# The last key's probabilities turned on VectorE, and squared keys in two rounded passes, in a fused perceiver layer

## The chip, the cores and the metric

The kernel runs on one core of a Trainium2 chip. The metric is the device time of one execution in microseconds (us); lower is better. Each time given is the median of the runs made, and the profile is one further execution with its own time.

## The reference

The layer updates x (32 batches of 32 tokens, width 512, 16 heads of 32) in three residual steps, each behind a layer norm, all in fp32.

```python
x = x + xattn(layernorm(x), ctx, ...)     # ctx: 32 batches of 257 keys
x = x + attn(layernorm(x), ...)
x = x + ffn(layernorm(x), ...)

def xattn(query, key, value, mask, Wq, bq, Wk, bk, Wv, bv, Wo, bo, rel_emb):
    q, k, v = ...                         # projections, 16 heads of 32
    scores = einsum('bhtd,bhsd->bhts', q, k) * scale + relative_bias
    weights = softmax(where(mask, scores, -inf))
    return einsum('bhts,bhsd->bhtd', weights, v) @ Wo.T + bo

def attn(x, q_weight, v_weight, out_w, out_b):
    q = einsum('tbm,mhd->tbhd', x, q_weight)
    q_sq = einsum('tbhd,tbhd->tbh', q, q)
    squared_dist = q_sq[:, None] + q_sq[None, :] - 2 * einsum('tbhd,sbhd->tsbh', q, q)
    weights = softmax(-squared_dist * inv_sqrt_d)
    ...                                   # weights on the tokens, then projections

def ffn(x, w_gate, w_up, w_down):         # integer weights / 127, hidden 1536
    return (silu(x @ wg.T) * (x @ wu.T)) @ wd.T
```

Two details matter here. The cross attention has 257 keys, one more than two tiles of 128, so each batch has a last key by itself, called the tail below. And in the second step the keys are the queries: the term of the query's own square is the same for all keys of a softmax and drops out, the square of the key does not, so each logit is the product less half the key's square (scaled afterwards).

## The kernel before, in words

The program is written by hand: each of the engines (TensorE `pe`, VectorE `dve`, ScalarE `act`, GpSimd `pool`, SyncE `sp`, which issues most DMAs) has its own instruction list, and they meet only through semaphores. The order on each engine is the order of its list.

**Block 1, cross attention.** Batches go in 16 pairs (`NPAIR`). On TensorE, `step(p, par)` computes the scores of pair p while it makes the keys and the values of pair q = p + 1: scores of the first batch, key group 0, scores of the second batch, key group 1, `attend(p - 1)`, key groups 2 and 3, four tiles of values. Every key and value product runs as three passes of a high and a low part (`mm3`, line 491) in the rounded format F32R, 48 matmuls of 128x512 each for keys and values.

`attend` takes the probabilities of the pair before. `tail_share` (line 546) multiplies the diagonal `ptdiag` of the tail's probabilities with columns of a block mask, 16 fp32 matmuls, so that each of the 32 rows of a head holds that head's tail probability; `heads` (line 554) multiplies the values with the turned probabilities `PT`, 64 fp32 matmuls. An fp32 matmul shows as two instructions in the profile. Both write bank 4.

VectorE's `step(p)` adds bias and mask (1205), takes the maxima (1210), and after ScalarE's exponentials divides (`norm`, 1214 and 1217) and turns the probabilities in 32x32 blocks (`probs_turned`, 1227), one batch after the other. In between come `out_move` of the pair before (1238 and 1245: the tail's share, from PSUM, times the tail's value, then added to the heads' result), `scan` of the feed-forward weights (1253), and `tail_diag` (1232). ScalarE's `step` evicts the four key groups and runs the exponentials between them: the second half of the second batch's come after key group 2. SyncE's `move_probs` copies `turned` into `PT` in 16 DMAs a pair. GpSimd's `step` makes the mask, copies queries and the tail's keys, then in `bias_made` (427) waits for `p_turned`, adds masks and relative bias for the next pair, and in `split_ctx` (399) makes the low part of the context after that, for which TensorE's next keys wait (`cx_lo`).

The last pair turns its probabilities on TensorE and uses `tail_diag` and `tail_share` on bank 0.

**Block 2, attention on the tokens themselves.** Eight tiles of 128 tokens. TensorE turns the queries (`turn_q2`), ScalarE copies them and squares them (`sq`), VectorE sums the squares by head (`squares`, 1335, into `qsq`), GpSimd puts the queries on a block diagonal `q2bd` (474) and the sums on a diagonal `dq` (479). `logits2` (751 and 755) starts a bank with one fp32 matmul of `halfneg`, minus a half on the blocks, and `dq`, then adds 16 products of the queries. VectorE and ScalarE do the softmax, ScalarE spreads the turned probabilities (`pbd`, 1033), TensorE applies them (`attend2`, 767) and projects (`project2`, 779), and VectorE adds the result (`block2_out`, 1341). The loop's order on TensorE is `attend2(i)`, `turn_q2(4 + i)` while i < 4, `logits2(i + 2)`, `project2(i)`. The first two logits stand ahead of the loop, between query projections.

**Block 3, the feed-forward**, runs from about 576 us to the end and is not touched.

Of the kernel before, what the change touches and what calls it, by code (L numbers as in the profile page):

```python
# [21 lines left out]
def perceiver_kernel(  # L22
# [29 lines left out]
    with ExitStack() as keep:  # L52
# [18 lines left out]
        def sem(name):  # L71
# [8 lines left out]
        halfneg = R.put("halfneg", [P, P])  # L80
# [29 lines left out]
        turned = R.put("turned", [P, 4, 2, 2, HG, T])  # L110
        p_at = R.at = kt_at + 4 * G * TOK + 128
        Pn = R.put("Pn", [P, 2, HG, S])
        PT = R.put("PT", [P, G, 2, 2, HG, T])
# [51 lines left out]
        dq = R.put("dq", [P, 2, H, Q32])  # L165
        zT = R.put("zT", [P, G, P])
        R = Region(small_at)
        qsq = R.put("qsq", [P, NT, H])
        m2, s2, rs2 = (R.put(n, [P, H]) for n in ("m2", "s2", "rs2"))
        oT2 = oT[:].rearrange("p g t b -> p g (t b)")  # L170
# [40 lines left out]
            sem(n) for n in ("pt_filled", "pt_made", "ptdiag_made", "o_filled", "otail_made", "o_moved"))  # L211
        p_turned, pt_in, pt_last = sem("p_turned"), sem("pt_in"), sem("pt_last")
# [44 lines left out]
        def _(sp):  # L257
# [6 lines left out]
            def move_probs(p):  # L264

                wait_alone(sp, p_turned, 2 * p + 2)
                if not (isinstance(p, int) and p == 0):
                    wait_alone(sp, o_filled, p)
                for kq in range(4):
                    for g in range(G):  # L270
                        sp.dma_start(PT[kq * Q32:(kq + 1) * Q32, g], turned[g * Q32:(g + 1) * Q32, kq]).then_inc(pt_in, 16)

# [89 lines left out]
        def _(pool):  # L362
# [93 lines left out]
            pool.wait_ge(ptdiag_made, NPAIR)  # L456
# [7 lines left out]
            for i in range(NT):  # L464
# [7 lines left out]
                for r in range(HG):  # L472
# [6 lines left out]
                pool.tensor_tensor(dq[:, i % 2], qsq[:, i, :].unsqueeze(2).to_broadcast([P, H, Q32]),  # L479
                                   eye32[:].unsqueeze(1).to_broadcast([P, H, Q32]), ALU.mult).then_inc(dq_made, 1)  # L480
# [7 lines left out]
        def _(pe):  # L488
# [70 lines left out]
            def attend(p, par, biased):  # L559
                pe.wait_ge(ptdiag_made, p + 1)  # L560
# [4 lines left out]
                tail_share(bank[4])  # L565
# [125 lines left out]
            pe.wait_ge(ptdiag_made, NPAIR)  # L691
# [53 lines left out]
            def logits2(i):  # L745
                pe.wait_ge(dq_made, i + 1)
                pe.wait_ge(q2bd_made, i + 1)
                if i >= 2:
                    pe.wait_ge(l2_made, i - 1)
                L = bank[i % 2]  # L750
                pe.matmul(L[:], halfneg[:], dq[:, i % 2].rearrange("p h s -> p (h s)"), start=True, stop=False,  # L751
                          skip_group_check=True)
# [364 lines left out]
        def _(dve):  # L1117
# [107 lines left out]
            def probs_turned(p, b):  # L1225
                dve.wait_ge(norm_done, 2 * p + b + 1)
                dve.transpose(turned[:, :, :, b].rearrange("p q c r t -> p r c q t"),  # L1227
# [28 lines left out]
            def step(p, first=False):  # L1256
# [8 lines left out]
                if not first:  # L1265
                    out_move(p - 1, p)
                scan(p)
                norm(p, 1)
                tail_diag(p)
                probs_turned(p, 1)  # L1270

            dve.wait_ge(vt_made, 1)
# [215 lines left out]
```

## Time and profile before

| | |
|---|---|
| time, median of 3 runs | 722.55 us (722.12 to 722.57) |
| the profiled execution's own time | 722.39 us |
| its span, first to last instruction | 720.6 us |
| TensorE, matmuls busy | 701.3 us (97%) |
| VectorE, ScalarE, GpSimd busy | 406.3, 328.9, 247.0 us |
| granted clock of TensorE, mean | 0.999 |
| cross-attention loop, `tail_share` on TensorE | 512 instructions, 10.5 us busy |
| block 2, `halfneg` on TensorE | 16 instructions, 8.5 us busy |

Times are microseconds unless marked ns. PE is TensorE's matmuls, PEld its weight loads, DVE VectorE, ACT ScalarE, POOL GpSimd, SPq SyncE's queue. Matmuls are pipelined, so a line's busy time counts overlaps once, and a group's mean of one instruction is longer than its share of the busy time. Busy engines need not set the time: the chain of waits, followed back from the last instruction, tells which work did. Idle time of an engine off that chain costs nothing.

### The profile page before, as it was taken

The page shows a single profiled execution, that of the slowest core. Times are in us where ns is not written, and L with a number is a line of the kernel's source. Part 1 is how long each engine was busy: PE and PEld are TensorE (multiplying, and loading weights), DVE is VectorE, ACT ScalarE, POOL GpSimd, SP SyncE. Part 2 cuts the span into 40 slices and gives each one's busy share as a digit, 9 for nine tenths or more (in the row PEclk, how much of TensorE's full clock was granted, in tenths as well). Part 3 has the DMA queues.
Part 4 walks back from the last instruction along what each step waited for, and adds up shares of the span by engine and source line. Part 5 has one row for each costly group of instructions (what it writes and reads, how often), then busy time and mean ns, then how long its engine had stood idle before and what let it go on. Part 6 is the DMA issues. An engine that isn't in the chain of part 4 may idle for free.

```text
span 720.6 us, 17184 instructions
## 1 busy us (share of the span) xinstructions
PE 701.3 (97%) x6777; PEld 530.1 (74%) x6777; DVE 406.3 (56%) x800; ACT 328.9 (46%) x643; POOL 247.0 (34%) x195
## 2 busy tenths in 40 slices
PE   8999999999999999999999999899999899999996
PEld 7887787777778778777777877447655478888885
DVE  5735447337535634744554465475487876666564
ACT  5435345435336444543543443312566755554551
POOL 2721642652563364256236427101874000000000
PEclk9999999999999999999999999999999999999999
DMA  8440523433442442343335264000020044446431
GB/s 330 166 176 5 152 77 115 121 86 110 112 120 91 118 129 76 112 117 98 109 99 153 72 228 130 5 2 0 1 89 2 29 114 141 140 134 203 147 115 60
DMA packets 29479, 77.20 MB, mean 107 GB/s; under 512 B 6016, under 2 KB 8704, under 8 KB 26368
## 3 DMA queue, kind: packets, MB, share of 16 engines
q1 hardware_dynamic: 28720, 74.55, 34.0%
q10 hardware_dynamic: 720, 2.10, 0.8%
q8 instruction: 29, 0.48, 0.3%
q14 instruction: 10, 0.08, 0.0%
HBM read 58.80 MB, written 2.10 MB: 85 GB/s over the span
## 4 chain that ended last, share of the span: by engine, by line
PE 89%; DVE 4%; ACT 3%; issue 1%; POOL 1%; DMA 1%; DVEq 0%; POOLq 0%; ACTq 0%
PE bank L491 68%; PE bank L719 4%; PE bank L779 4%; PE bank L529 3%; PE bank L554 3%; PE bank L546 1%; PE bank L767 1%; PE bank L755 1%; PE bank L751 1%; DVE xres L1146 1%; POOL ctxT L399 1%; ACT pbd L1033 1%; PE bank L670 1%; DMA wk_s<-in_wk 1%; PE bank L641 1%
## 5 line engine op out<-in xcount | busy, mean ns | idle before, releaser
L491 PE MATMUL bank<-ctxT,wkT 128*128 128x512 f32 x768 | 188.0, 397 | 0.5 <-POOL ctxT L399 0.2
L491 PE MATMUL bank<-wvT,ctxT 128*128 128x512 f32 x768 | 176.9, 389 | 0.0
L491 PEld LDWEIGHTS bank<-ctxT,wkT 128*128 128x128 f32 x768 | 140.6, 188 | 42.0 <-issue 12.0
L491 PEld LDWEIGHTS bank<-wvT,ctxT 128*128 128x128 f32 x768 | 144.1, 188 | 29.8
L1205 DVE TENSOR_TENSOR Pn<-bank,biasmask 128x257 f32<-128x257 f32 x128 | 45.5, 419 | 165.4 <-PE bank L529 165.4
L427 POOL TENSOR_TENSOR biasmask<-relbias,maskf 128x1028 f32<-128x1028 f32 x32 | 70.1, 2211 | 176.5 <-DVE turned L1227 174.9
L491 PE MATMUL bank<-xn3T,wT 128*128 128x512 f32 x384 | 93.8, 396 | 1.4 <-DVE wT L1347 0.9
L897 ACT COPY V<-bank 128x512 f32<-128x512 f32 x64 | 37.6, 588 | 108.0 <-PE bank L491 107.8
L491 PEld LDWEIGHTS bank<-xn3T,wT 128*128 128x128 f32 x384 | 71.8, 188 | 20.0 <-DVE wT L1347 1.7
L892 ACT ACTIVATE kT<-bank,biases 128x512 f32<-128x512 f32 x64 | 44.0, 689 | 86.4 <-PE bank L491 54.3
L399 POOL TENSOR_TENSOR ctxT<-ctxs,ctxT 128x2048 fp32r<-128x2048 f32 x15 | 69.1, 4604 | 8.1 <-ACT qT L931 8.1
L960 ACT ACTIVATE Pn<-Pn,nmax 128x257 f32<-128x257 f32 x128 | 63.4, 499 | 3.4 <-DVE nmax L1210 3.4
L491 PE MATMUL bank<-wT,hT 128*128 128x512 f32 x192 | 48.1, 393 | 0.3 <-DVE hT L1402 0.3
L491 PEld LDWEIGHTS bank<-wT,hT 128*128 128x128 f32 x192 | 35.7, 188 | 8.6 <-DVE hT L1402 0.7
L1210 DVE TENSOR_REDUCE nmax<-Pn 128x4 f32<-128x1028 f32 x32 | 39.2, 1224 | 1.1
L1227 DVE STREAM_TRANSPOSE turned<-Pn 128x1024 f32<-128x1024 f32 x30 | 37.2, 1242 | 1.5
L1217 DVE TENSOR_SCALAR Pn<-Pn,rsum 128x257 f32<-128x257 f32 x128 | 36.6, 350 | 1.1
L1097 ACT CAST hT<-hf 128x512 fp32r<-128x512 f32 x24 | 14.9, 621 | 38.6 <-DVE hf L1397 38.6
L1347 DVE TENSOR_TENSOR wT<-w_int,wT 128x1024 fp32r<-128x1024 int32 x24 | 29.4, 1224 | 4.1 <-ACT wT L1060 4.1
L779 PE MATMUL bank<-w,zT 128*128 128x512 f32 x64 | 29.5, 604 | 0.7 <-ACT zT L1021 0.7
L901 ACT CAST ctxT<-ctxs 128x2048 fp32r<-128x2048 f32 x15 | 28.5, 1901 | 2.2 <-DMA ctxs<-in_ctx 2.2
L1397 DVE SCALAR_TENSOR_TENSOR hf<-bank,sg 128x512 f32<-128x512 f32 x24 | 16.6, 691 | 22.2 <-PE bank L491 15.9
(149 smaller groups left out, 834.6 us busy)
## 6 DMA issues: line engine op xcount, KB each, us to landing
ctxs<-in_ctx SPq DMA_DIRECT2D x15, 1024.0 KB, 4.8
PT<-turned SPq DMA_DIRECT2D x240, 64.0 KB, 2.0
w_int<-in_ffn_w SPq DMA_DIRECT2D x24, 512.0 KB, 3.7
w_scan<-in_ffn_w SPq DMA_DIRECT2D x16, 576.0 KB, 3.8
w_int<-in_ffn_w SPq DMA_DIRECT2D x24, 256.0 KB, 2.7
xres<-in_x_bt SPq DMA_DIRECT2D x2, 1024.0 KB, 12.9
xres<-in_x_tb SPq DMA_DIRECT2D x1, 2048.0 KB, 8.4
masku<-in_mask SPq DMA_DIRECT2D x16, 64.2 KB, 4.1
```

What stands on the lines that cost most here:

```text
L399: pool.tensor_tensor(ctxT[par][:, LO], ctxs[:], ctxT[par][:, HI].bitcast(F32), ALU.subtract).then_inc(cx_lo, 1)
L427: pool.tensor_tensor(biasmask[:, b], relbias[:], maskf[:, b].unsqueeze(1).to_broadcast([P, HG, S]), ALU.add).then_inc(bm_made, 1)
L491: ins = pe.matmul(dst, lhs(a), rhs(b), start=first and n == 0, stop=last and n == len(passes) - 1)
L779: ins = pe.matmul(bank[3 + i % 2][:], zT[:, g, :], w2[:, g, :], start=g == 0, stop=g == G - 1)
L892: act.activation(kT[:, g, :, 0:SF], src[:].rearrange("p (b s) -> p b s", b=2), ACT.Identity, bias=bkc[:, g:g + 1]).then_inc(k_made, 1)
L897: act.copy(V[:, par, i, :], src[:]).then_inc(v_made, 1)
L960: act.activation(Pn[:, b, r, 0:S], Pn[:, b, r, 0:S], ACT.Exp, bias=nmax[:, b, r:r + 1], accum_out=ssum[:, b, r:r + 1]).then_inc(exp_done, 1)
L1205: dve.tensor_tensor(Pn[:, b, r, 0:S], bank[at + r][:, 0:S], biasmask[:, b, r, :], ALU.add).then_inc(s_biased, 1)
L1210: dve.tensor_reduce(nmax[:, b, :], Pn[:, b, :, 0:S], AX.X, ALU.max, negate=True).then_inc(max_made, 1)
L1217: ins = dve.tensor_scalar(Pn[:, b, r, 0:S], Pn[:, b, r, 0:S], rsum[:, b, r:r + 1], None, ALU.mult)
L1227: dve.transpose(turned[:, :, :, b].rearrange("p q c r t -> p r c q t"), Pn[:, b, :, 0:SF].rearrange("p r (c q s) -> p r c q s", c=2, q=4)) ...
L1347: dve.tensor_tensor(wT[:, par, 0:2, LO, :], w_int[:, par, 0:2, :], wT[:, par, 0:2, HI, :].bitcast(F32), ALU.subtract).then_inc(gu_lo, 1)
```

## The change

The tail's probabilities of pairs 0 to 14 no longer go through TensorE. VectorE turns the tail column, repeated 32 times, in 32x32 blocks (`tail_turned_`, in the place of `tail_diag`), into the last 64 elements of each row of `turned`. These rows are now 576 elements long instead of 512, and the same 16 DMAs a pair carry them into `PTx`. `out_move` reads the tail's probabilities there instead of the share in PSUM. `attend` drops the wait for the diagonal and `tail_share`; SyncE gains the waits `tail_put` and `otail_made`. The last pair is as before.

In block 2 `squares` splits each sum into a part rounded to F32R and the rest (a copy and a subtraction on VectorE, each behind a wait). GpSimd makes a diagonal of each. `logits2` starts its bank with two passes of `halfneg` in F32R, one for each part, instead of one fp32 matmul. Buffers move by some kilobytes to make room.

```diff
--- before.py
+++ after.py
@@ -77,7 +77,7 @@
         ident = R.put("ident", [P, P])
         blockmask = R.put("blockmask", [P, P])
         eye32 = R.put("eye32", [P, Q32])
-        halfneg = R.put("halfneg", [P, P])
+        halfneg = R.put("halfneg", [P, P], F32R)
         xres = R.put("xres", [P, NT, D])
         stats = R.put("stats", [P, NT, 6])
         mv = R.put("mv", [P, NT, 2])
@@ -107,10 +107,13 @@
         kt_at = R.at
         kT = R.put("kT", [P, G, 2, S])
 
-        turned = R.put("turned", [P, 4, 2, 2, HG, T])
-        p_at = R.at = kt_at + 4 * G * TOK + 128
+
+
+        PART = (2 * 2 * HG + 2) * T
+        turned = R.put("turned", [P, 4, PART])
+        p_at = R.at = kt_at + 4 * G * TOK + 1152
         Pn = R.put("Pn", [P, 2, HG, S])
-        PT = R.put("PT", [P, G, 2, 2, HG, T])
+        PTx = R.put("PTx", [P, G, PART])
         m_at = R.at
         relbias = R.put("relbias", [P, HG, S])
         biasmask = R.put("biasmask", [P, 2, HG, S])
@@ -162,11 +165,16 @@
         q2bd = Region(m_at, q_at - m_at).put("q2bd", [P, 2, G, 4, HG, Q32])
         R = Region(o_at, kt_at - o_at)
         lg2, e2, p2, p2T = (R.put(n, [P, H, Q32]) for n in ("lg2", "e2", "p2", "p2T"))
-        dq = R.put("dq", [P, 2, H, Q32])
         zT = R.put("zT", [P, G, P])
         R = Region(small_at)
         qsq = R.put("qsq", [P, NT, H])
+        qsq2 = R.put("qsq2", [P, NT, 2, H], F32R)
         m2, s2, rs2 = (R.put(n, [P, H]) for n in ("m2", "s2", "rs2"))
+        PT = PTx[:, :, 0:PART - 2 * T].rearrange("p g (c b r t) -> p g c b r t", c=2, b=2, r=HG)
+        tail_in_place = PTx[:, :, PART - 2 * T:PART].rearrange("p g (b t) -> p b g t", b=2)
+        turned6 = turned[:, :, 0:PART - 2 * T].rearrange("p q (c b r t) -> p q c b r t", c=2, b=2, r=HG)
+        turned_tail = turned[:, :, PART - 2 * T:PART].rearrange("p r (b t) -> p b r t", b=2)
+        dq = R.put("dq", [P, 2, 2, H, Q32], F32R)
         oT2 = oT[:].rearrange("p g t b -> p g (t b)")
         xh = (xh_first, xh_second)
 
@@ -209,6 +217,7 @@
             sem(n) for n in ("s_filled", "s_biased", "max_made", "exp_done", "rs_made", "norm_done"))
         pt_filled, pt_made, ptdiag_made, o_filled, otail_made, o_moved = (
             sem(n) for n in ("pt_filled", "pt_made", "ptdiag_made", "o_filled", "otail_made", "o_moved"))
+        tail_put = sem("tail_put")
         p_turned, pt_in, pt_last = sem("p_turned"), sem("pt_in"), sem("pt_last")
         qs_made, bm_made, mask_read, maskf_made = (
             sem(n) for n in ("qs_made", "bm_made", "mask_read", "maskf_made"))
@@ -264,11 +273,13 @@
             def move_probs(p):
 
                 wait_alone(sp, p_turned, 2 * p + 2)
+                wait_alone(sp, tail_put, p + 1)
                 if not (isinstance(p, int) and p == 0):
                     wait_alone(sp, o_filled, p)
+                    wait_alone(sp, otail_made, p)
                 for kq in range(4):
                     for g in range(G):
-                        sp.dma_start(PT[kq * Q32:(kq + 1) * Q32, g], turned[g * Q32:(g + 1) * Q32, kq]).then_inc(pt_in, 16)
+                        sp.dma_start(PTx[kq * Q32:(kq + 1) * Q32, g, :], turned[g * Q32:(g + 1) * Q32, kq, :]).then_inc(pt_in, 16)
 
             def load_mask(q):
                 sp.dma_start(masku[:], mask[bass.ds(q, 1)].rearrange("o p b s -> (o p) b s")).then_inc(mask_in, 16)
@@ -453,7 +464,7 @@
             for i in range(NT):
                 pool.tensor_tensor(xres[:, i, :], xres[:, i, :], ob_bc[:], ALU.add).then_inc(xb_made, 1)
             pool.wait_ge(s_biased, 8 * NPAIR)
-            pool.wait_ge(ptdiag_made, NPAIR)
+            pool.wait_ge(ptdiag_made, 1)
             for u in range(2):
                 ins = pool.memset(q2bd[:, u], 0.0)
             ins.then_inc(q2bd_zero, 1)
@@ -476,8 +487,11 @@
                 ins.then_inc(q2bd_made, 1)
                 pool.wait_ge(q2bd_made, i + 1)
                 pool.wait_ge(sq_read, i + 1)
-                pool.tensor_tensor(dq[:, i % 2], qsq[:, i, :].unsqueeze(2).to_broadcast([P, H, Q32]),
-                                   eye32[:].unsqueeze(1).to_broadcast([P, H, Q32]), ALU.mult).then_inc(dq_made, 1)
+                for part in (HI, LO):
+                    ins = pool.tensor_tensor(dq[:, i % 2, part],
+                                             qsq2[:, i, part].bitcast(F32).unsqueeze(2).to_broadcast([P, H, Q32]),
+                                             eye32[:].unsqueeze(1).to_broadcast([P, H, Q32]), ALU.mult)
+                ins.then_inc(dq_made, 1)
                 if i == 1:
                     pool.wait_ge(xh_made, 2 * NT)
                     pool.wait_ge(bc_in, 32)
@@ -557,12 +571,10 @@
                 return ins
 
             def attend(p, par, biased):
-                pe.wait_ge(ptdiag_made, p + 1)
                 pe.wait_ge(v_made, 4 * p + 4)
                 pe.wait_ge(pt_in, 256 * p + 256)
                 pe.wait_ge(s_biased, biased)
                 pe.sem_inc(passed, 1)
-                tail_share(bank[4])
                 heads(bank[4], par, 0)
                 heads(bank[4], par, 1).then_inc(o_filled, 1)
 
@@ -688,7 +700,7 @@
             pe.wait_ge(wtop_made, 1)
             pe.wait_ge(w2_made, 3)
             pe.transpose(bank[2][0:1, 0:P], wtop[:], ident[:]).then_inc(wtop_filled, 1)
-            pe.wait_ge(ptdiag_made, NPAIR)
+            pe.wait_ge(ptdiag_made, 1)
             pe.wait_ge(pt_made, 2)
             pe.wait_ge(pt_last, 2)
             tail_share(bank[0])
@@ -748,8 +760,10 @@
                 if i >= 2:
                     pe.wait_ge(l2_made, i - 1)
                 L = bank[i % 2]
-                pe.matmul(L[:], halfneg[:], dq[:, i % 2].rearrange("p h s -> p (h s)"), start=True, stop=False,
-                          skip_group_check=True)
+
+                for part in (HI, LO):
+                    pe.matmul(L[:], halfneg[:], dq[:, i % 2, part].rearrange("p h s -> p (h s)"), start=part == HI,
+                              stop=False, skip_group_check=True)
                 for g in range(G):
                     for n in range(4):
                         ins = pe.matmul(L[n * Q32:(n + 1) * Q32, g * P:(g + 1) * P],
@@ -1224,8 +1238,13 @@
 
             def probs_turned(p, b):
                 dve.wait_ge(norm_done, 2 * p + b + 1)
-                dve.transpose(turned[:, :, :, b].rearrange("p q c r t -> p r c q t"),
+                dve.transpose(turned6[:, :, :, b].rearrange("p q c r t -> p r c q t"),
                               Pn[:, b, :, 0:SF].rearrange("p r (c q s) -> p r c q s", c=2, q=4)).then_inc(p_turned, 1)
+
+            def tail_turned_(p):
+
+                dve.wait_ge(norm_done, 2 * p + 2)
+                dve.transpose(turned_tail, Pn[:, :, :, SF].unsqueeze(3).to_broadcast([P, 2, HG, T])).then_inc(tail_put, 1)
 
             def tail_diag(p):
                 dve.wait_ge(norm_done, 2 * p + 2)
@@ -1235,7 +1254,8 @@
 
             def out_move(p, p1, o=bank[4], at_end=False):
                 dve.wait_ge(o_filled, p1)
-                dve.tensor_tensor(otail[:], o[:, 2 * G * T:4 * G * T].rearrange("p (b g t) -> p b g t", b=2, g=G),
+                share = o[:, 2 * G * T:4 * G * T].rearrange("p (b g t) -> p b g t", b=2, g=G)
+                dve.tensor_tensor(otail[:], share if at_end else tail_in_place,
                                   vtailT[:, bass.ds(2 * p, 2), :].unsqueeze(3).to_broadcast([P, 2, G, T]), ALU.mult
                                   ).then_inc(otail_made, 1)
                 dve.wait_ge(otail_made, p1)
@@ -1266,7 +1286,7 @@
                     out_move(p - 1, p)
                 scan(p)
                 norm(p, 1)
-                tail_diag(p)
+                tail_turned_(p)
                 probs_turned(p, 1)
 
             dve.wait_ge(vt_made, 1)
@@ -1332,7 +1352,9 @@
 
             def squares(i):
                 dve.wait_ge(qn_made, i + 1)
-                dve.tensor_reduce(qsq[:, i, :], sq[:, i % 2].rearrange("p (h d) -> p h d", h=H), AX.X, ALU.add
+                link2(dve.tensor_reduce(qsq[:, i, :], sq[:, i % 2].rearrange("p (h d) -> p h d", h=H), AX.X, ALU.add))
+                link2(dve.tensor_copy(qsq2[:, i, HI], qsq[:, i, :]))
+                dve.tensor_tensor(qsq2[:, i, LO], qsq[:, i, :], qsq2[:, i, HI].bitcast(F32), ALU.subtract
                                   ).then_inc(sq_read, 1)
 
             def block2_out(i):
```

## Rows read from the trace of the kernel before

**Rows 1.** The page: granted clock in 40 slices, and the chain by engine.
```profile
PEclk9999999999999999999999999999999999999999
...
PE 89%; DVE 4%; ACT 3%; issue 1%; POOL 1%; DMA 1%; DVEq 0%; POOLq 0%; ACTq 0%
```

**Rows 2.** The chain of waits, one middle pair and the next: start, us, what.
```profile
193.53 0.58 PE bank L546 x32
...
219.56 1.09 PE bank L554 x78
```

**Rows 3.** Timeline of TensorE's matmuls, 192.5 to 196.5: start, us, what.
```profile
193.46 0.65 PE L546 MATMUL bank<-ptdiag,blockmask 128*32 128x64 f32 x32
193.93 1.28 PE L554 MATMUL bank<-PT,V 128*32 128x32 f32 x128
195.13 1.66 PE L491 MATMUL bank<-ctxT,wkT 128*128 128x512 f32 x6
```

**Rows 4.** Timeline of VectorE and GpSimd in the same pair.
```profile
199.89 0.18 DVE L1214 RECIPROCAL rsum<-ssum 128x4 f32<-128x4 f32 x1 [1.10 <-ACT Pn L960]
...
201.28 0.43 DVE L1232 TENSOR_TENSOR ptdiag<-Pn,eye 128x256 f32<-128x256 f32 x1
...
201.63 1.24 DVE L1227 STREAM_TRANSPOSE turned<-Pn 128x1024 f32<-128x1024 f32 x1
...
203.05 4.38 POOL L427 TENSOR_TENSOR biasmask<-relbias,maskf 128x1028 f32<-128x1028 f32 x2 [11.54 <-DVE turned L1227]
...
207.39 4.61 POOL L399 TENSOR_TENSOR ctxT<-ctxs,ctxT 128x2048 fp32r<-128x2048 f32 x1
```

**Rows 5.** Timeline of TensorE, 210 to 213.
```profile
212.33 0.97 PE L491 MATMUL bank<-ctxT,wkT 128*128 128x512 f32 x3
```

**Rows 6.** Groups by line and shape: busy us, mean ns, then idle before.
```profile
L491 PE MATMUL bank<-ctxT,wkT 128*128 128x512 f32 x768 | 188.0, 397 | 0.5 <-POOL ctxT L399 0.2 <-DVE ctxT L1164 0.2
...
L1373 DVE STREAM_TRANSPOSE p2T<-p 128x512 f32<-128x512 f32 x8 | 5.7, 711 | 0.3
...
L1369 DVE RECIPROCAL rs<-s 128x16 f32<-128x16 f32 x8 | 2.0, 253 | 0.3
```

**Rows 7.** SyncE's timeline in that pair, and the page's median time to landing.
```profile
203.03 10.02 SPq L271 DMA_DIRECT2D PT<-turned  x16
...
PT<-turned SPq DMA_DIRECT2D x240, 64.0 KB, 2.0
```

**Rows 8.** Waits of TensorE: us in total, times, longest.
```profile
PE bank L554 <- issue: 2.2, 3, 1.1
```

**Rows 9.** The chain of waits in block 2.
```profile
511.77 0.86 PE bank L751 x2
...
513.64 1.06 PE bank L751 x2
...
515.70 3.00 PE bank L491 x12
...
536.03 1.01 PE bank L767 x32
...
543.13 1.01 PE bank L767 x32
...
556.94 1.01 PE bank L767 x32
...
563.65 1.05 PE bank L767 x32
```

**Rows 10.** Timeline of GpSimd, 503 to 532.
```profile
508.09 1.05 POOL L479 TENSOR_TENSOR dq<-qsq,eye 128x512 f32<-128x512 f32 x1 [1.91 <-DVE qsq L1335]
...
511.91 1.05 POOL L479 TENSOR_TENSOR dq<-qsq,eye 128x512 f32<-128x512 f32 x1
```

**Rows 11.** Timeline of VectorE and ScalarE in one tile of block 2.
```profile
536.07 0.69 DVE L1341 TENSOR_TENSOR xres<-bank,xres 128x512 f32<-128x512 f32 x1 [1.26 <-PE bank L779]
...
540.00 2.50 ACT L1033 COPY pbd<-p2T 32x512 f32<-32x512 f32 x4 [1.25 <-DVE p2T L1373]
```

## The prediction

> **What bounds the kernel now.** I read the chain of waits first, then one pair of the attention loop in the timeline, then block 2's loop, and for each the wait that ends last. The chain is TensorE for 89% of the span [rows 1], so a TensorE instruction taken away is worth its time wherever no second chain stands close behind. In a middle pair the tail's share stands on the chain with 0.58 us [rows 2]. The timeline gives its worth better: the first tail matmul starts at 193.46, the first heads matmul at 193.93, the next key matmul at 195.13 [rows 3]. From start to start the tail is 0.47 us of an attend of 1.67.
>
> The second chain close behind runs over four engines. The second half of the softmax waits for ScalarE, which evicts the third key group in between. Then VectorE divides (from 199.89, after 1.10 us of waiting), makes the tail's diagonal (201.28, 0.43 us) and turns the probabilities (201.63 to 202.87) [rows 4]. GpSimd waits for that last turn: the two bias masks from 203.05, then the split of the next context from 207.39 to 212.00 [rows 4]. TensorE starts the next pair's keys at 212.33 [rows 5]. GpSimd is thus 0.33 us ahead of TensorE, and every pair repeats it. That is all the cover there is for anything longer on VectorE between 199.89 and 202.87.
>
> In block 2, TensorE sets the period too: 7.10 us from one attend2 to the next (536.03 to 543.13), and 6.71 in later tiles that turn no queries (556.94 to 563.65) [rows 9].
>
> **Part 1, the tail's share on TensorE.** It goes from 15 of 16 pairs; the last keeps it. 15 x 0.47 = 7.05 us. Bounds: 32 matmuls at the heads' pace (1.20 us for 128 [rows 3], 9.4 ns each) are 0.30, so 4.5 us; the chain's 0.58 makes 8.7 us. I take 0.47, because start to start is what the queue behind it feels. Does the other chain let it through? It starts at the third key group, which comes after the attend in TensorE's order, so it moves ahead by the same 0.47, and the 0.33 us ahead stays. VectorE's wait of 1.10 us before the second division shrinks to about 0.63, still a wait. So all 15 count.
>
> **Part 2, VectorE's step.** The diagonal (0.43) becomes a transpose of 128x256 with a repeated source. No row shows one of this size. 128x1024 takes 1.24 [rows 4] and 128x512 0.711 [rows 6], a straight line with 1.04 ns an element and 0.18 fixed, so 0.45. Bounds: 0.43 and, if the repeated source defeats the line, 1.24. I take 0.45: 0.02 more, out of 0.33 us of cover, so nothing. The product with the tail values then reads on-chip memory instead of PSUM, some hundredths before VectorE's wait, nothing either.
>
> **Part 3, the moves.** Each of 16 copies a pair carries rows of 2,304 instead of 2,048 bytes. SyncE issues them from 203.03 for 10.02 us [rows 7]; the last lands about 2.0 us later [rows 7], at 215.0. The attend that waits for them begins near 218.98 (219.56 less the tail's 0.58) [rows 2], so they are 3.9 us early. An eighth more bytes, charged to issue and landing alike, is 1.5 us: covered. The two waits that SyncE gains (the tail turned, the last product read) are behind events that VectorE passes ahead of the last turn, which SyncE awaits anyway. Queued behind on SyncE are the next context and the next mask, wanted in the next pair. Nothing.
>
> **Part 4, block 2's squares on TensorE.** One fp32 matmul of 128x512 is two instructions and 0.86 us [rows 9]. Two passes in the rounded format are two instructions of 0.245 (188.0 us for 768 [rows 6]), 0.49. That saves 0.37 a tile, 3.0 us over 8 tiles where TensorE sets the pace. Bounds: 0 if the new ones run at the old 0.43 each, and 3.0.
>
> **Part 5, what feeds them.** VectorE adds a copy and a subtraction of 128x16 with a wait each. Nearest is the 128x16 reciprocal, 0.25 [rows 6]: 0.55 a tile with the gaps. In the loop this is hidden: VectorE is done with the squares and waits for the projection before 536.07. GpSimd makes two dq instead of one, 1.05 more a tile [rows 10]. In the steady loop this is hidden as well, since dq is made a whole tile ahead. At the start it is not. The first dq waits for the first squares (508.09) and the second began at 511.91 [rows 10], done at 512.96, just ahead of its matmul at 513.64 [rows 9]. Now the first starts 0.55 later, and both are 1.05 longer: 512.96 + 2.65 = 515.6. TensorE is ready 0.37 earlier than now, at 513.27, and waits 2.3 us. The second logits then end at 515.6 + 0.49 + 1.01 = 517.1 instead of 515.70 [rows 9], 1.4 late (1.01 being 1.87 from the first to the second start less 0.86). The query projections that follow, and the first probabilities that wait for them, are late by the same.
>
> From there the loop gives it back. Six tiles follow with 0.37 less each, if nothing else holds. The other chain of a tile: VectorE starts on the projected rows at 536.07, ScalarE ends the spread of the turned probabilities at 540.00 + 2.50 [rows 11], and attend2 can start at about 542.55, 6.5 us after the projection's end. In tiles of 7.10 - 0.37 = 6.73 that is covered; in the two of 6.71 - 0.37 = 6.34 it is not, and they get 0.2 each. So 4 x 0.37 + 2 x 0.2 = 1.9 back, less 1.4: 0.5 gained, and I take 0.4 for a collision or two on the way. Bounds: 3.0 gained (the start hides), 1.4 lost (nothing given back).
>
> **Sum.** 722.39 (the profiled execution, 0.16 below the median of 722.55) - 7.05 - 0.4 = 714.9 us, 1.0% less. One thing more can move it: TensorE waits twice about 1 us in the heads for nothing that the profile names (2.2 us in three waits [rows 8]), and shorter code may move these. I leave them, with 1 us either way in the range.
>
> **Rivals.**
> - *Block 2 loses what its start costs.* For it: GpSimd's second dq has only 0.7 us ahead of its matmul. Against: six tiles in which dq is a tile early. The loop would stay at its present pace: 722.39 - 7.05 + 1.4 = 716.7. Chance 0.16.
> - *Block 2 takes it all, and the tail's 0.58 counts.* 722.39 - 8.7 - 3.0 = 710.7, or 712.3 with 0.47. For it: only the chain's 0.58. Against: dq cannot be early at the start. Chance 0.10.
> - *VectorE's new step takes the pair loop.* From 0.43 + 0.33 = 0.76 us for the tail's transpose, GpSimd's split is late, and every pair after the first pays. If a repeated source costs like 1,024 elements, 1.24, it is 0.48 over in 14 pairs, 6.7 us, and the time is about 721.6. Against: the diagonal reads the same repeated source and takes 0.43 for as many elements [rows 4]. Chance 0.05.
> - *Slower: the moves land late.* Decisive from 3.9 us more for 16 copies, 0.24 each over 0.63. If a longer row were cut in two and each copy took 1.0 us, the last would be 6 us later, 2.1 beyond its cover, in 14 pairs: 29 us, less 7.4, some 744 us. Against: a row is still one piece, an eighth longer. Chance 0.04.
> - *TensorE's clock falls in the new wait.* The granted clock reads nine tenths or more, the level of 2.4 GHz, in every slice [rows 1], through waits of up to 1.1 us [rows 8]; the new one is 2.3. At 1.2 GHz the 24 query matmuls behind it would cost another 24 x 0.245 = 5.9 us: 720.8. Chance 0.03. On this bears the Trainium skill, "TensorE: Matmul & The Clock Gate", Part 1: an engine that has been idle is put back to half its clock until it has been busy again. By that rule the wait could cost such a stretch; by the rows, none of this case's waits did.
>
> My forecast has 0.60, other ways 0.02.
>
> **Range and chances.** My own case runs from 713.2 to 716.4: the two waits of TensorE 1 us either way, block 2 another 0.7. With most of the first two rivals, 712.1 to 717.5 holds 8 in 10. A measurement of this kernel can tell about 0.2%, 1.4 us, from no change. Faster takes my case, the first two rivals and the clock's (0.89, rounded down for what I have not seen, to 0.88); same holds most of VectorE's rival and other ways, 0.06; slower the moves and as much again unseen, 0.06.
>
> **What would show it.** A middle pair takes 25.45 us now (219.56 less 193.53 and 0.58 [rows 2]) and then about 24.98, the heads follow the second key group directly, and the tail's transpose shows 0.45 us. GpSimd's split still ends about 0.3 us ahead of the keys; if TensorE waits for it there, part 2 is wrong. In block 2, TensorE waits about 2.3 us for the second dq, the pair of passes shows 0.49, tiles run at 6.7 and then 6.5 us, and from the first attend2 to the seventh passes 1.9 us less than now. What makes me wrong most easily: block 2's start, where several waits follow one another, and a pair loop in which a later wait than I see takes part of the 0.47.

## The result, and the profile after

The changed kernel takes 720.64 us (median of 20 runs, 718.29 to 722.75) against 722.64 for the kernel before on the same chips: a ratio of 0.9966, 95% interval 0.9955 to 0.9977. That is 2.5 us less (0.34%) by the ratio, 2.0 by the medians, where 7.5 were forecast. The sign was right; the time lies outside the range of 712.1 to 717.5. The profiled execution took 721.67 us, with a mean granted clock of 0.995 (0.999 before). The 20 runs spread with that clock: seven at 0.998 took 718.3 to 719.6 us, the eight at 0.993 and 0.995 took 720.9 to 722.8.

Two points of TensorE's timeline divide the difference. The first matmul of block 1's output projection starts at 460.43 before and 455.36 after: the pair loop gained 5.07 us. From there to the seventh attend2 are 103.15 us before and 107.34 after: block 2 lost 4.19.

**The page of the kernel after** answers to [rows 1]:

```profile
PEclk9999999999999999999999999999999999999999
...
PE 68%; DVE 11%; POOL 8%; issue 7%; ACT 5%; DVEq 0%; POOLq 0%; ACTq 0%
```

TensorE has 68% of the chain instead of 89%, VectorE and GpSimd 19 instead of 5. The clock's line shows nothing here; a slice of 18 us is too coarse for it.

**The pair loop.** The timeline of the kernel after, TensorE, two steps (start, us, what, and in brackets the idle time before):

```profile
209.71 0.72 PE L543 MATMUL bank<-kT,qs 32*32 32x257 f32 x32
210.36 3.04 PE L505 MATMUL bank<-ctxT,wkT 128*128 128x512 f32 x12
...
216.93 1.30 PE L568 MATMUL bank<-PTx,V 128*32 128x32 f32 x128
218.16 5.75 PE L505 MATMUL bank<-ctxT,wkT 128*128 128x512 f32 x24
...
234.72 0.72 PE L543 MATMUL bank<-kT,qs 32*32 32x257 f32 x32
235.68 2.57 PE L505 MATMUL bank<-ctxT,wkT 128*128 128x512 f32 x10 [0.25 <-POOL ctxT L410]
```

The attend is heads alone, as forecast. But one step starts its keys right behind the scores (210.36) and the next waits for GpSimd's split of the context (235.68). VectorE, ScalarE and GpSimd in the same two steps:

```profile
197.92 0.18 DVE L1228 RECIPROCAL rsum<-ssum 128x4 f32<-128x4 f32 x1 [0.67 <-ACT Pn L974]
...
199.31 0.45 DVE L1247 STREAM_TRANSPOSE turned<-Pn 128x256 f32<-128x256 f32 x1
...
205.40 4.61 POOL L410 TENSOR_TENSOR ctxT<-ctxs,ctxT 128x2048 fp32r<-128x2048 f32 x1
...
214.31 1.28 ACT L906 ACT_TABLE_LOAD   x1 [3.90 <-PE bank L543]
...
222.21 1.34 DVE L1273 TENSOR_REDUCE wmax<-w_scan 128x1152 int32 x1
223.47 0.17 DVE L1228 RECIPROCAL rsum<-ssum 128x4 f32<-128x4 f32 x1
...
230.95 4.59 POOL L410 TENSOR_TENSOR ctxT<-ctxs,ctxT 128x2048 fp32r<-128x2048 f32 x1
```

In the first step VectorE waits 0.67 us before its second division (197.92; forecast 0.63) and the split ends at 210.01, 0.35 ahead of the keys, just as forecast. In the second, ScalarE loads a function table for 1.28 us behind the scores (214.31), before it can evict the first key group. Everything after it is later, VectorE goes from the scan into the second division with no wait (223.47), and the split ends at 235.54. The loads, from the groups of the kernel after:

```profile
L906 ACT ACT_TABLE_LOAD x7 | 9.0, 1283 | 27.2 <-PE bank L543 27.2
```

Seven loads, one in every second pair: ScalarE's loop body holds two pairs and runs seven times, and the load stands at its first activation. The kernel before has the same seven. Its own second step, not among the rows ahead of the prediction, shows what was there to be read:

```profile
224.18 1.34 DVE L1253 TENSOR_REDUCE wmax<-w_scan 128x1152 int32 x1
225.44 0.17 DVE L1214 RECIPROCAL rsum<-ssum 128x4 f32<-128x4 f32 x1
...
232.93 4.61 POOL L399 TENSOR_TENSOR ctxT<-ctxs,ctxT 128x2048 fp32r<-128x2048 f32 x1
...
237.78 2.58 PE L491 MATMUL bank<-ctxT,wkT 128*128 128x512 f32 x10
```

No wait ahead of the division here either, and a split that ends 0.24 us ahead of the keys. In such a step the split hangs on the scores, not on the third key group, so it does not move when the attend gets shorter: 0.24 us ahead, less the 0.47 by which TensorE was to move, is 0.23 late, and the wait is 0.25. From scores to scores a step in the middle of the loop took 25.45 us before (186.24 to 211.68 to 237.13); after, 25.01 where no wait for the split falls (209.71 to 234.72) and 25.31 where one does (184.40 to 209.71): 0.44 saved in the one, 0.14 in the other.

**Waits and moves.** TensorE's waits after (us in total, times, longest) answer to [rows 8], SyncE's line to [rows 7]:

```profile
PE bank L781 <- ACT pbd L1047: 4.6, 7, 1.1
PE bank L765 <- POOL dq L491: 2.2, 1, 2.2
...
PE bank L568 <- issue: 1.8, 3, 1.0
PE bank L505 <- POOL ctxT L410: 1.7, 7, 0.2
```

```profile
201.18 10.02 SPq L282 DMA_DIRECT2D PTx<-turned  x16
```

**Block 2.** TensorE after, to hold against [rows 9]:

```profile
506.56 0.61 PE L765 MATMUL bank<-dq,halfneg 128*128 128x512 f32 x2
...
510.43 0.73 PE L765 MATMUL bank<-dq,halfneg 128*128 128x512 f32 x2 [2.24 <-POOL dq L491]
...
512.44 0.80 PE L505 MATMUL bank<-xn_hi,qwp 128*128 128x512 f32 x1
513.04 0.63 PE L505 MATMUL bank<-xn_lo,qwp 128*128 128x512 f32 x1
513.47 1.05 PE L505 MATMUL bank<-xn_hi,qwp 128*128 128x512 f32 x2
...
519.76 1.08 PE L781 MATMUL bank<-pbd,q2n 128*32 128x128 f32 x32 [0.29 <-ACT pbd L1047]
...
534.45 1.08 PE L781 MATMUL bank<-pbd,q2n 128*32 128x128 f32 x32 [0.75 <-ACT pbd L1047]
...
542.30 1.08 PE L781 MATMUL bank<-pbd,q2n 128*32 128x128 f32 x32 [1.07 <-ACT pbd L1047]
...
562.70 1.08 PE L781 MATMUL bank<-pbd,q2n 128*32 128x128 f32 x32
```

Stretches of the same kernel (busy us of each engine, then the granted clock):

```profile
505.00:510.00 5.00, 3.19 (x42) 2.26 (x40) 2.29 (x4) 2.76 (x4) 4.66 (x7) 1.00 0.00 0
510.00:515.00 5.00, 4.58 (x40) 3.34 (x41) 4.79 (x9) 0.34 (x1) 4.76 (x6) 0.67 0.01 3
515.00:520.00 5.00, 4.71 (x27) 3.51 (x30) 2.92 (x4) 3.21 (x6) 4.69 (x6) 0.99 0.00 0
```

The wait for the second diagonal is there as forecast, 2.24 us. Behind it the granted clock reads 0.67, a mean of the levels of 1.2 and 2.4 GHz, and passes that start 0.23 apart at full clock start 0.43 to 0.60 apart. The first attend2 comes 64.40 us after the output projection instead of 61.33: 3.07 late, of which the wait explains about 1.5 (below). Then the tiles do not run at 6.7: they take 7.17, 7.52, 7.85, 7.04, 7.04 and 6.32, and TensorE waits in each of the first six for the spread probabilities (`pbd`). VectorE and GpSimd in that loop answer to [rows 10, 11]:

```profile
503.97 0.60 DVE L1356 CAST qsq<-qsq 128x16 fp32r<-128x16 f32 x1
504.60 0.98 DVE L1357 TENSOR_TENSOR qsq<-qsq,qsq 128x16 fp32r<-128x16 f32 x1
...
522.01 1.59 DVE L1392 TENSOR_TENSOR p<-e,rs 128x512 f32<-128x512 f32 x1
523.63 0.71 DVE L1395 STREAM_TRANSPOSE p2T<-p 128x512 f32<-128x512 f32 x1
...
503.49 2.06 POOL L491 TENSOR_TENSOR dq<-qsq,eye 128x512 fp32r<-128x512 f32 x2 [2.36 <-DVE qsq L1357]
...
522.01 2.50 POOL L491 TENSOR_TENSOR dq<-qsq,eye 128x512 fp32r<-128x512 f32 x2
```

The cast and the subtraction of 16 elements take 0.17 and 0.18 alone (at 502.96 and 503.17), and 0.60 and 0.98 here. Their ends agree with GpSimd's: the cast at 504.57, as GpSimd's first diagonal ends (503.49 and half of 2.06), the subtraction at 505.58, as the second ends (505.55). The product of 128x512 takes 1.59 beside GpSimd's diagonals, and these stretch too, from 2.06 to 2.50. In four later tiles it takes 1.47 to 1.61, mostly beside GpSimd's addition to `xres`, which the kernel before has as well; one product of that kernel, at 524.02, shows the same with 1.39. The transpose, the sums and the reciprocal beside the same GpSimd work keep their times.

The wait alone does not bring the clock down. Experiment 9 has the whole change with one edit in the pair loop; in its profile the same wait, and the stretch in which it ends, read:

```profile
506.51 0.72 PE L765 MATMUL bank<-dq,halfneg 128*128 128x512 f32 x2 [2.22 <-POOL dq L491]
...
505.00:510.00 5.00, 3.49 (x42) 2.62 (x43) 4.79 (x9) 0.63 (x1) 4.82 (x5) 1.00 0.01 3
```

There the first attend2 comes 1.46 late, and from it to the seventh pass 41.79 us (41.82 before, 42.94 in the kernel after): 1.43 lost in all. So the fall of the clock goes with some 2.8 of the 4.19 us: 1.6 at the start and 1.15 in the loop. The 20 runs agree: the seven at 0.998 have a median of 718.73 us, the eight at 0.993 and 0.995 one of 721.51.

### The profile page after: what moved, and what is told of

Its sections match the earlier page's. It is cut to its first block, busy times and chain, and to the rows that moved or that the text cites. A ratio compares the mean times of both kernels' runs of the same rounds, so it can differ in the third digit from the quotient of the medians.

```text
span 719.9 us, 16271 instructions
## 1 busy us (share of the span) xinstructions
PE 694.2 (96%) x6297; PEld 525.2 (73%) x6297; DVE 415.9 (58%) x816; ACT 328.6 (46%) x643; POOL 255.7 (36%) x203
## 4 chain that ended last, share of the span: by engine, by line
PE 68%; DVE 11%; POOL 8%; issue 7%; ACT 5%; DVEq 0%; POOLq 0%; ACTq 0%
PE bank L505 53%; POOL ctxT L410 4%; PE bank L731 4%; PE bank L543 2%; POOL biasmask L438 2%; DVE Pn L1231 2%; ACT Pn L974 2%; PE bank L568 2%; PE bank L793 1%; DVE turned L1241 1%; ACT pbd L1047 1%; DVE wmax L1273 1%; DVE p L1392 1%; PE bank L621 1%; PE bank L781 1%
```

## The experiments

Ratios are to the kernel before, run beside each, with their 95% intervals.

**1. The two parts by themselves.** The tail part alone keeps the fp32 squares; the squares part alone keeps the tail's share on TensorE.

> Only the tail's part of the change; the squares of block 2 go in one fp32 pass as before. Theory of two halves (the gain came from the pair loop, cut because every second step's split is late; block 2 gave back 4.2 us): the first matmul after the loop stands where the changed kernel has it, 5.1 us earlier than before, block 2 is as before, and the time is about 717.5 us. Rival (block 2 is only later because the pair loop ends earlier, whatever its squares): the time stays near 720.6.

> Only the squares of block 2 as high and low parts; the tail goes through TensorE as before. Theory of two halves: block 2 loses about 4.2 us where the clock falls in the new wait, about 2 where it doesn't: 724.5 to 727. Rival (the squares by themselves gain, and lose only behind a shorter pair loop): 720 to 722.5.

Tail alone: 717.76 us, ratio 0.9918 [0.9897, 0.9940]. The output projection starts at 455.53 and block 2 takes 103.12 us, as before. Squares alone: 724.80 us, 1.0027 [1.0010, 1.0044]; block 2 takes 106.89, with the same wait of 2.2, a granted clock of 0.66 behind it, and `pbd` late by 4.2 us in six tiles. So each part alone does in its own stretch what it does in the whole change. The product of the ratios, 0.9918 x 1.0027 = 0.9945, lies a little below the measured 0.9966 [0.9955, 0.9977], within the spread of the two factors. By itself the squares part is a loss.

**2. The scan out of VectorE's way.** The tail part, with the scan behind the last turn, so that the split no longer waits for it.

```diff
-                scan(p)
                 norm(p, 1)
                 tail_turned_(p)
                 probs_turned(p, 1)
+                scan(p)
```

> The tail's part alone, and VectorE's scan of the feed-forward weights (1.34 us) comes after the last turn instead of ahead of the second division. Theory of the short chain (in every second step ScalarE loads a table for 1.28 us, VectorE then works without a pause from the first division to the last turn, and GpSimd's split is set from ahead of the attend): the step gets 1.3 us of cover, TensorE waits for the split in no step, all 14 pairs of steps show the 0.47, and the time is about 715.4. Rival (the pair loop lost 2 us to longer rows in the moves or to code that arrives late): no difference to the tail's part alone, about 717.5.

714.14 us, 0.9870 [0.9849, 0.9892]. In a step with a table load:

```profile
228.58 4.61 POOL L410 TENSOR_TENSOR ctxT<-ctxs,ctxT 128x2048 fp32r<-128x2048 f32 x1
...
232.90 0.72 PE L540 MATMUL bank<-kT,qs 32*32 32x257 f32 x32
233.54 3.04 PE L502 MATMUL bank<-ctxT,wkT 128*128 128x512 f32 x12
```

The split ends at 233.19, 0.35 ahead; no wait for it is left, from the second on every step takes 25.00 to 25.03 us, and the output projection starts at 451.47. The gain of 8.96 is more than 15 x 0.44 = 6.6: TensorE's two waits of 0.97 and 1.09 us in the heads, for nothing that the profile names, are gone too.

**3. The table load out of ScalarE's way.** The tail part, scan in its old place, and an activation of one element a row ahead of the wait for the scores, so that the table is loaded while ScalarE waits.

```diff
+                act.activation(spare[:], bqs[:, 0:1], ACT.Identity)
```

> The tail's part alone; ScalarE has a tiny activation ahead of its wait for the scores, so that the table that is loaded once in two steps is loaded while ScalarE waits. Theory of the short chain: the 1.28 us leave the chain, GpSimd's split is ahead of TensorE in every step, and the time is about 715.5, as with the late scan. If the table load isn't on that chain: as the tail's part alone, 717.8.

715.45 us, 0.9910 [0.9896, 0.9923]. The seven loads now stand ahead of the scores, VectorE waits 0.67 us before the second division in such a step as well, nothing waits for the split, both kinds of steps take 25.01 us, and the output projection starts at 453.30, 7.1 early (6.6 by the steps; the unnamed waits in the heads are 1.4 us instead of 2.2). By the total it cannot be told from the tail alone (0.9918), as the profiled execution lost time again in the output projection, where the granted clock is 0.87 from 453 to 465. What this run shows is the steps.

**4. Is the late scan a gain by itself?** The kernel before, with that edit alone.

> The kernel before, with only the scan of the next step put behind the last turn. If a step of the pair loop is set by TensorE and GpSimd's split is ready ahead of it anyway (0.24 to 0.33 us), the later scan gives nothing without the tail change: 722.7 +/- 0.7, the first x1 projection matmul at 460.4. If the late scan by itself removes the some 2 us of waits named issue in the heads, which were gone in the run with tail change and late scan, it gives about 720.7, and the surplus of 1.9 us over the forecast 7.05 there is explained by it.

723.0 us, 1.0001 [0.9989, 1.0012], and TensorE's unnamed waits in the heads are 2.9 us in three. The scan's place gains only once TensorE's step is shorter.

**5. The wait for the second diagonal.** The squares part, with the second logits behind the query projections.

```diff
-            logits2(1)
             ...
+            logits2(1)
```

> The squares' part alone, and TensorE makes the second logits after the last query projections instead of ahead of them, so the second dq has 5.6 us more. If only the wait of 2.2 us and the clock that fell behind it cost time: no wait, the clock stays at 2.4 GHz, 720 to 721 us. If GpSimd's second dq also slows VectorE in each tile (product with the reciprocal sums 1.6 us instead of 0.7): no wait and no fall of the clock, but tiles of 7.0 to 7.8 us remain, and the time is about 723.5 to 724.5.

725.31 us, 1.0030 [1.0012, 1.0048]: no better, and above both expectations. The runs spread with the clock, from 722.3 us at 0.999 to 727.9 at 0.994; the profiled one took 723.36 at 0.999. That wait is gone, but one of 2.72 us for `pbd` stands ahead of the first attend2. VectorE was held there:

```profile
514.80 1.34 DVE L1356 CAST qsq<-qsq 128x16 fp32r<-128x16 f32 x1
516.17 1.22 DVE L1357 TENSOR_TENSOR qsq<-qsq,qsq 128x16 fp32r<-128x16 f32 x1
...
518.30 1.00 DVE L1392 TENSOR_TENSOR p<-e,rs 128x512 f32<-128x512 f32 x1
```

From the first attend2 to the seventh pass 41.95 us.

**6. Half of GpSimd's diagonals.** The squares part without the low diagonal and its pass: the squares are then rounded to F32R.

```diff
-                for part in (HI, LO):
+                for part in (HI,):
```

> The squares' part alone, with the diagonal of the low parts and its pass left out (so the squares are rounded); VectorE still splits the sums. If GpSimd's second diagonal is what slows VectorE and keeps TensorE waiting: VectorE's product back at 0.7 us, the wait for the second dq at most 0.6, no fall of the clock there, tiles of about 6.5 us, and the time about 720.5. If VectorE's own copy and subtraction were the cost: tiles stay above 7 us and the time above 723.

720.84 us, 0.9981 [0.9972, 0.9991]; block 2 takes 100.91 us. With half of GpSimd's work VectorE's product falls to a mean of 0.90 us, the cast to 0.41 and the subtraction to 0.23 (1.13, 0.52 and 0.64 in the squares alone). This takes away a pass and a wait as well, so it does not settle the cause alone.

**7. VectorE's operands out of the shared memory.** The squares part, GpSimd's work unchanged: the exponentials stay in the logits' PSUM bank and the sums of squares go to PSUM, so that the cast reads PSUM and the subtraction and the product have one on-chip and one PSUM input.

```diff
-                act.activation(e2[:], lg2[:], ACT.Exp, scale=2.0 * INV).then_inc(e2_made, 1)
+                act.activation(bank[i % 2][:].rearrange("p (h s) -> p h s", h=H), lg2[:], ACT.Exp, scale=2.0 * INV).then_inc(e2_made, 1)
...
-                link2(dve.tensor_copy(qsq2[:, i, HI], qsq[:, i, :]))
+                link2(dve.tensor_copy(qsq2[:, i, HI], sums))
...
-                link2(dve.tensor_tensor(p2[:], e2[:], hs(rs2[:]), ALU.mult))
+                link2(dve.tensor_tensor(p2[:], logits, hs(rs2[:]), ALU.mult))
```

> The squares' part alone, with two diagonals as in the change, but the exponentials and the sums of squares lie in PSUM, so VectorE's product, copy and subtraction have at most one operand in on-chip memory that GpSimd shares. If VectorE waits for GpSimd at that memory: product 0.7 us and the two small ones 0.2 to 0.3 in every tile, tiles of 6.5 to 6.8, the wait of 2.2 us for the second dq stays, with the clock behind it, and the time is 721 to 722.5. If VectorE is slow for another reason (its order, the semaphores): no difference to the squares' part alone, 724.8.

724.75 us, 1.0022 [1.0006, 1.0038]. The groups of this kernel, and then those of the kernel after (busy us, mean ns):

```profile
L1394 DVE TENSOR_TENSOR p<-bank,rs 128x512 f32<-128x512 f32 x8 | 5.5, 691 | 0.3
...
L1359 DVE TENSOR_TENSOR qsq<-bank,qsq 128x16 fp32r<-128x16 f32 x8 | 1.4, 174 | 0.3
L1358 DVE CAST qsq<-bank 128x16 fp32r<-128x16 f32 x8 | 1.4, 174 | 0.3
```

```profile
L1392 DVE TENSOR_TENSOR p<-e,rs 128x512 f32<-128x512 f32 x8 | 10.1, 1259 | 0.3
...
L1357 DVE TENSOR_TENSOR qsq<-qsq,qsq 128x16 fp32r<-128x16 f32 x8 | 4.8, 604 | 0.3
L1356 DVE CAST qsq<-qsq 128x16 fp32r<-128x16 f32 x8 | 3.0, 376 | 0.3
```

By the median it is not told apart from the squares alone. But VectorE is no longer held, and the loop does what was forecast: 39.74 us from the first attend2 to the seventh, 2.08 less than before (forecast 1.9), and the first comes 1.54 late (forecast 1.4). That is its profiled execution, which kept its clock (0.999, through a wait of 2.2 us for the second diagonal) and took 721.8 us; with VectorE held and the clock kept, the loop took 41.79 and 41.95. Seven of the 12 runs did not, at 0.993 or 0.994, and took 724.7 to 726.6; the other five took 721.1 to 724.1.

**8. Both mends of block 2.** The same, with the second logits behind the query projections.

> As the run with PSUM operands, and TensorE makes the second logits after the last query projections. If the wait for the second dq and the clock behind it are the other half of the loss: no wait of TensorE above 1.2 us in block 2, the clock stays at 2.4 GHz, and another 2 us come off: about 720. If not: as with PSUM operands alone.

720.50 us, 0.9968 [0.9954, 0.9981]. Block 2 takes 100.65 us, 2.5 less than before. One of 11 runs has a clock below 0.998. So the wait for the second diagonal costs its own 1.5 us and, in 7 of 12 runs, some 3.6 more (medians 725.4 and 721.8 of the two kinds of runs above). That those runs lost it behind this wait is concluded from the profiles of the kernel after and of the squares alone, where the clock falls there; none of the seven was profiled.

**9. All together.** The whole change with the late scan; the same with both mends of block 2; and that with the table loaded early as well.

> The whole change and the late scan alone. The pair loop should give what it gave with the tail part alone and the late scan (first x1 projection matmul near 451.5, 9 us early), and block 2 should lose what the squares alone lost (1.7 to 3.7 us, by whether the granted clock falls behind the wait for the second diagonal): 716 to 718. If the losses of the two parts are independent, the ratio is about 0.9870 + 0.0027 = 0.990.

> The whole change, the late scan, the exponentials and sums of squares in the PSUM bank, and the second logits behind the query projections. If the three causes (split behind the scan, VectorE held by GpSimd, the wait for the second diagonal) are what took the gain, the sum of the late scan's run and of the mended squares' run holds: 722.7 - 8.6 - 2.3 = 711.8, range 711 to 713. If the two interact, more than 714.

> The same with ScalarE's table loaded ahead of its wait for the scores as well. If the late scan already gives the split all the cover it needs, no further gain: 711.8 +/- 0.7. If the scores of the steps with a table load still end late for something, up to 1 us less.

With the scan alone: 715.89 us, 0.9905 [0.9886, 0.9923]. With block 2 mended too: 712.26 us, 0.9851 [0.9833, 0.9869] (expected 711.8). With the early table: 711.80 us, 0.9837 [0.9824, 0.9851], not told apart from the one without. TensorE's waits in the kernel with scan and mends:

```profile
PE bank L782 <- ACT pbd L1048: 1.6, 3, 1.2
...
PE bank L766 <- POOL dq L492: 0.4, 1, 0.4
PE bank L569 <- issue: 0.3, 1, 0.3
```

Its output projection starts 9.2 us early (451.25), and block 2 takes 100.70 us, 2.45 less. The two account for 11.6 us against 11.0 by the medians, more than four times what the change gave as it was made.

## Why the prediction was wrong

**Part 1, the tail's share (7.05 us).** The price was near: 0.44 a step, 6.6 in all, wherever nothing else holds. What failed is the cover: "GpSimd is thus 0.33 us ahead of TensorE, and every pair repeats it", and with it "all 15 count". The timeline of one step had been read for all. There are two kinds, and in those with a table load the chain to the split starts at the scores. Seven steps gained 0.14: 8 x 0.44 + 7 x 0.14 = 4.5, and the pair loop gave 5.07; of the rest, 0.4 are shorter unnamed waits (1.8 us instead of 2.2). The rival on VectorE's step had the place and not the cause: it asked for 0.76 us of new work, and none was needed where the slack does not move along.

**Part 2 (the transpose, 0.45).** Right: 445 ns.

**Part 3 (the moves).** Right: issued in 10.02 us as before, never waited for. In the step shown the last issue ends at 211.20 and the attend starts at 216.93.

**Part 4 (two passes, 0.49 for 0.86).** Right in the mended loop, where the tiles take 6.71 and then 6.60 and 6.31 us as against 7.10 and 6.71 [rows 9]. On the chain there the pair of passes has 0.47.

**Part 5, the start.** The wait (2.3 forecast, 2.24 measured) and the delay (1.4 and, with the clock held, 1.5) were right. The clock was put at 3 in 100, by waits of up to 1.1 us that had left it alone. It fell in the profiled execution, at a price of about 1.6 us at the start (3.07 late, less 1.5), and the loop behind it was 1.15 longer than with the clock kept. The rival's 720.8 us agrees with the median by chance only: it put 5.9 us on the clock and kept the pair loop's 7.05. The Trainium skill, "TensorE: Matmul & The Clock Gate", Part 1, has an idle engine put back to half its clock until it has been busy again; the trace agrees, with a granted clock of 0.67 in the stretch behind the wait and 0.99 in the next. Behind a wait of the same length two other profiles, of experiments 7 and 9, read 1.00, so here it is a matter of the single run.

**Part 5, the loop.** "In the loop this is hidden" failed twice over, for the copy and subtraction priced at 0.55 and for the second diagonal. Each was priced by its own duration; what they do to one another was not asked. Beside GpSimd the two take a mean of 0.98, and the product, which the change does not touch, went from 0.78 to 1.26. From the end of the projection to attend2 VectorE had no such time left, and it became the bound of the tile: from the first attend2 to the seventh passed 1.12 us more, where 1.9 less was forecast. The hold accounts for the 1.9: in the two profiles with the same work on VectorE and the clock kept, the loop takes 41.79 and 41.95 us, as before (41.82). What is beyond, 1.12 here and 0.69 in the squares alone, stands in the two profiles in which the clock fell. With the operands in PSUM and GpSimd's work unchanged, 2.08 less came. The Trainium skill bears on this ("GPSIMD Engine Reference", 1. Specifications): GpSimd shares its interfaces to the on-chip memory with VectorE, in contention with VectorE instructions that have two inputs there or run in a 2-port mode. The trace agrees: the product and the subtraction have two such inputs and are held, the sums, the reciprocal and the transpose have one and are not. Whether the cast, which is held with one input, runs in such a mode no run here shows.

**The terms side by side.** Forecast: 7.05 + 0.4 = 7.5. The profiles: 5.07 - 4.19 = 0.88, and 0.72 by the executions' own times; the median shows 2.0, since in many runs the clock falls less than in the profiled one. With the clock kept the profiles give 5.07 - 1.43 = 3.6, and the seven runs at 0.998 are 3.9 below the median of the kernel before. (The prediction's own case should by its own terms reach up to 716.6, not 716.4; nothing hangs on it.)

**What stays open.** Why the two long unnamed waits in the heads went away with the tail part and the late scan together (one of 0.65 us is left, at the end), and with neither alone. They are most of what that run gained beyond 6.6 us, and no run takes them away by themselves. The DMA records of the traces point at the program's own code: all 31 such waits in these profiles end 1.2 to 1.6 us after a packet of 16 KB on the queue that the page calls `instruction` (before: packets end at 117.15 and 423.67, and TensorE goes on at 118.39 and 424.96). In the kernel after, such a packet starts at 417.63, 0.5 us ahead of its heads, and TensorE waits 1.01; in the run with the late scan it starts at 411.58, 3.6 us ahead, and nothing waits. That is agreement in time; no run tests it, nor what moves the packet's start.

## What to carry to other kernels

A loop whose body is unrolled has as many kinds of steps as copies: read slack in each kind before multiplying it by the number of steps, and ask which event the second chain starts from, since slack that hangs on an earlier event does not move with the work removed. Work added to an engine that is off the path still costs where it runs beside an engine that shares a memory port: price such instructions by rows taken while the other engine runs, or let one of the inputs be in PSUM. And a new wait on TensorE has the price of the wait and, in the runs in which the granted clock falls, of the matmuls behind it.

## What the runs showed of the hardware

- A VectorE instruction of 128x16 that takes 0.17 us takes up to 1.34 beside GpSimd, and one of 128x512 up to 1.61 for 0.69. With one input in PSUM (the cast's only one) they take 0.174 and 0.691 in the mean of eight tiles.
- A transpose of a source repeated 32 times costs what one of distinct elements costs by the straight line of [rows 4, 6]: 0.445 us for 128x256.
- A table load of ScalarE takes 1.28 us. In this loop one stands at the first activation of each pass of a body of two pairs (seven in all); an activation of one element a row, 0.20 us, moved it out of the chain.
- Behind one wait of TensorE of 2.2 us the granted clock was 0.67 and 0.66 in two profiles and stayed at 1.00 in two others; behind the waits of up to 1.1 us in the heads of the kernel before [rows 8] it stayed at nine tenths or more. In the early table's run (experiment 3) it was 0.87 over 12 us behind waits of 0.64 and 0.95. The kernel before is not free of it either: 4 of the 29 runs beside experiments 3, 6, 7 and 8 had a mean clock of 0.996 and took 724.1 to 725.2 us, and where it falls there no profile shows.
